# Distance attention: DVE takes 768 instead of 512 columns of a step's last unit, and the sums' product and the inversions come a unit later

## The chip, the cores and the metric

The kernel runs on one core of one Trainium2 chip. The metric is the device time of one execution in microseconds (us); for the kernel before it is 2694.44 us, the median of three runs (2693.54 to 2696.85).

PE is TensorE (matrix products into PSUM), DVE is VectorE, ACT is ScalarE, POOL is GpSimd, SP is the queue that starts DMAs. Each engine runs its own list of instructions in order. An instruction waits for others only through semaphores: `wait_ge` ahead of it, `then_inc` on what it waits for.

## The reference

A small transformer of four layers on x of 2048 rows and 128 columns, float32, each with a layer norm ahead of it and its result added to x:

1. distance attention with 16 heads of 64 (the part that changes),
2. a feed-forward layer whose operands are rounded to 4-bit values in blocks of 16,
3. causal attention with rotary positions,
4. a layer that multiplies in the frequency domain.

In distance attention the weight of a key for a query falls with their distance:

```
d = sqrt(max(|q|^2 + |k|^2 - 2 q.k, 0))
W = (EPS + d) ** -2                    EPS = 1e-4
W = W / (EPS + sum of W over the keys)
A = G * (W @ V);  out = concat(A) @ W_out + b_out
```

## The kernel before, in words

The heads are taken in 8 pairs, the queries in 4 blocks of 512. A pair and a block make a **step** (32 steps). In a step the 2048 keys are taken in 16 **units** of 128 keys. A unit is a tile `weights[:, u % 24, :]` of 128 keys by 1024 columns: 512 queries of the first head, then 512 of the second. The ring holds 24 units.

The road of a unit:

- PE, `distances`: four matrix products into one of two PSUM buffers `scores` (L551, L552).
- DVE, `clip` (L771): times -2 and max with 0, from PSUM into the ring. It waits until the unit that lay 24 before in the ring is used up (`mixing`, `summed`).
- ACT, in batches of 16 units, one step's: square roots (L614) of 8, 4 and 4 units, and then, in two spans of 8 units, Ln with EPS as bias (L623) and Exp with scale -2 (L625). So (EPS + d) ** -2 is made as exp(-2 ln(EPS + d)). A table load stands ahead of the roots (L608) and of the logarithms (L615). The third root waits for the clip of the step's unit 15.
- PE, `mix` (L569), 23 units behind `distances`: values times weights into `mixed`.
- POOL (L665, L669): the sum of the units of a step into `sums`, 15 additions.

**The halved unit.** In steps 1 to 27 (`HALVED`) ACT leaves out the last 512 columns of the step's unit 15 in the second span, and DVE makes them, in the function `half`: part 0 adds EPS in place (L780), parts 1 to 4 are inverses of 128 columns each (L784), part 5 squares (L787), each behind the one ahead through the semaphore `half_chain`. Part 5 raises `halved`, for which POOL's sum of unit 15 (L658) and PE's mix of unit 15 (L561) wait.

**The end of a step.** When POOL's sum is complete, PE multiplies it with ones (piece "D", function `total`, L495). Then DVE adds EPS (`denominator`, L794), inverts in four pieces of 128 columns (`invert`, L801), and multiplies with `mixed` and the gate (`apply_gate`, L806 and L809); PE projects out (piece "O", L506) and DVE adds it to x (`add_out`, L852).

**The order.** PE and DVE both walk through the units in the same double loop, step s and unit c. In each unit PE makes the distances of unit c, the mix of 23 units before, and then at most one piece out of `pieces_of(s)`: projections and squared norms of the coming keys (K, NK) and queries (Q, NQ), values (V), the gate's projection (G), D and O. DVE makes the clip of unit c and then what belongs to the pieces of units c - 2, c - 1 and c. These places are written by hand. Thus D of step s - 2 stands in unit 4 of step s, the denominator in unit 4, the inversions in units 5, 6, 9 and 11, the gate in 12; parts 0 to 4 of `half` of step s - 1 stand in units 9, 13, 13, 14, 15 of step s, and part 5 in unit 2 of step s + 1. Nothing on PE in unit 5 begins before D of unit 4 is issued, and PE can be at most two units ahead of the clips, as there are two PSUM buffers of scores.

Of the kernel before, what the change touches and what calls it, by code (L numbers as in the profile page):

```python
# [16 lines left out]
P = 128  # L17
# [5 lines left out]
QB = 512  # L23
# [77 lines left out]
def distance_attention(nc, ctx, x, xnT, constants, x_in, pairs_in, pairs_out, table_in, k_store, fp4_in, fp4_out, next_moments):  # L101
# [6 lines left out]
    def sb(name, shape, dt=F32):  # L108
        return ctx.enter_context(nc.sbuf_tensor(f"da_{name}", shape, dt))
# [4 lines left out]
    def sem(name):  # L114
        return ctx.enter_context(nc.semaphore(f"da_{name}"))
# [5 lines left out]
    RING = 24  # L121
# [4 lines left out]
    SPANS = {4: (4,), 8: (4, 4), 16: (8, 8)}  # L126
    LAST_SPANS = (4, 4, 4, 2, 2)
    HALVED = range(1, STEPS - 4)

    head_w = sb("head_w", [P, 2, PW])  # L130
    table = sb("table", [P, PAIR_TABLE])
# [5 lines left out]
    weights = sb("weights", [P, RING, 2 * QB])  # L137
# [28 lines left out]
    half_chain = sem("half_chain")  # L166
# [49 lines left out]
    add_k, keep_k = table[:, 2 * P:2 * P + 1], table[:, 2 * P + 1:2 * P + 2]  # L216
    add_q, keep_q = table[:, 2 * P + 2:2 * P + 3], table[:, 2 * P + 3:2 * P + 4]
    K_STORES, K_LOADS, Q_MOVES, RDEN_PIECES = 8, 4, 8, 4
    INVERT_AT = (5, 6, 9, 11)
    FP4_PARTS = 10  # L220
    FP4_SHAPES = ((CHUNK, CHUNKS * E), (CHUNK, CHUNKS * E), (P, INNER))
    FP4_LEVEL = 3
# [7 lines left out]
    def pieces_of(s):  # L230

        if s == STEPS:
            return {4: ("D", s - 2), 5: ("G", s - 2), 9: ("G", s - 1), 10: ("O", s - 2)}
        if s == STEPS + 1:
            return {6: ("D", s - 2), 7: ("O", s - 2)}
        if s == 0:
            return {2: ("K", 0, 2), 4: ("NK", 0, 2), 6: ("K", 0, 3), 8: ("NK", 0, 3), 9: ("V", 0, 0), 10: ("Q", 1),
                    11: ("V", 0, 1), 12: ("V", 0, 2), 13: ("NQ", 1), 14: ("V", 0, 3)}
        if s == 1:
            return {0: ("K", 1, 0), 2: ("NK", 1, 0), 5: ("K", 1, 1), 7: ("NK", 1, 1), 9: ("Q", 2), 11: ("NQ", 2),  # L240
                    13: ("V", 1, 0), 14: ("V", 1, 1)}
        p, j = divmod(s, BLOCKS)
        found = {4: ("D", s - 2), 11: ("G", s - 2), 13: ("O", s - 2)}
        if p + 1 < PAIRS:
            found[0], found[2], found[14] = ("K", p + 1, j), ("NK", p + 1, j), ("V", p + 1, j)
        if s + 1 < STEPS:
            found[6], found[9] = ("Q", s + 1), ("NQ", s + 1)
        return found
# [8 lines left out]
    def half_of(u):  # L257

        t, c = divmod(u, UNITS)
        return t - HALVED[0] + 1 if c == UNITS - 1 and t in HALVED else None  # L260

# [9 lines left out]
    for s in range(STEPS + 2):  # L271
        for c in range(UNITS):
            if c in pieces_of(s):
                side_at[pieces_of(s)[c]] = len(side_at)

    def bank_of(piece):
        return side_at[piece] % 2, side_at[piece] // 2
# [317 lines left out]
    @block.scalar  # L595
    def _(act):
        act.preload_act_table_set(SQRT_SET)
        for b in range(BLOCKS):
            act.wait_ge(have_moments, 4 * b + 4)
            act.activation(std[:, 4 * b:4 * b + 4], moments[:, 4 * b:4 * b + 4, 1], ACT.Sqrt,  # L600
                           bias=ln_eps).then_inc(have_std, 1)
            act.wait_ge(have_flipped, 4 * b + 4)
            act.activation(xnT[:, b * QB:(b + 1) * QB], mixed[:, b % 2, :], ACT.Copy).then_inc(have_xnT, 1)
        act.wait_ge(primed, 1)
        spans = first = 0
        for batch in BATCHES:
            if first:
                act.preload_act_table_set(SQRT_SET)  # L608
            u = first
            for root in ROOTS[batch]:  # L610
                w = weights[:, u % RING:u % RING + root, :]
                u += root
                act.wait_ge(clipped, u)
                act.activation(w, w, ACT.Sqrt).then_inc(rooted, root)  # L614
            act.preload_act_table_set(LOG_EXP_SET)  # L615
            for span in LAST_SPANS if first + batch == TOTAL else SPANS[batch]:
                w = weights[:, first % RING:first % RING + span, :].rearrange("p s q -> p (s q)")
                first += span
                if half_of(first - 1):
                    w = w[:, 0:span * 2 * QB - QB]  # L620
                spans += 1
                act.wait_ge(rooted, first)
                act.activation(w, w, ACT.Ln, bias=eps[:, 0:1]).then_inc(logged, 1)  # L623
                act.wait_ge(logged, spans)
                act.activation(w, w, ACT.Exp, scale=-2.0).then_inc(weighed, span)  # L625
        bank, n = bank_of(("D", LAST))
        o_bank, o_n = bank_of(("O", LAST - 1))
        act.wait_ge(side_full[bank], n + 1)
        act.wait_ge(side_full[o_bank], o_n + 1)
        act.activation(scaled[:, :], side[:, bank, :], ACT.Ln, bias=eps[:, 0:1]).then_inc(last_logged, 1)  # L630
        act.wait_ge(last_logged, 1)
        act.activation(scaled[:, :], scaled[:, :], ACT.Exp, scale=-1.0).then_inc(last_inverted, 1)
# [39 lines left out]
    def _(dve):  # L672
# [62 lines left out]
        def queries_rest(s):  # L735
            out, free = wait_full(("Q", s))
            full, square, top, rest, _ = scratch_of(("Q", s))
            dve.wait_ge(q_copied, s + 1)
            dve.scalar_tensor_tensor(square, out, bias(s // BLOCKS, OFF_BQ), full, ALU.add,
                                     ALU.mult).then_inc(q_squared, 1)  # L740
            dve.wait_ge(q_rounded, s + 1)
            dve.scalar_tensor_tensor(rest, out, bias(s // BLOCKS, OFF_BQ), top.bitcast(F32), ALU.add,
                                     ALU.subtract).then_inc(free, 1)
# [20 lines left out]
        def clip(g):  # L764
            dve.wait_ge(scored, g + 1)
            if g == SCRATCH_FROM:
                dve.wait_ge(q_loaded[0], 16 * Q_MOVES)
            if g >= RING:
                dve.wait_ge(mixing, g - RING + 1)
                dve.wait_ge(summed, g - RING + 1)  # L770
            dve.tensor_scalar(weights[:, g % RING, :], scores[:, g % 2, :], -2.0, 0.0,  # L771
                              ALU.mult, ALU.max).then_inc(clipped, 1)

        def half(t, part):

            u = (t + 1) * UNITS - 1
            w = weights[:, u % RING, QB:2 * QB]
            if part == 0:
                dve.wait_ge(rooted, u + 1)
                dve.tensor_scalar(w, w, EPS, None, ALU.add).then_inc(half_chain, 1)  # L780
            elif part < 5:
                dve.wait_ge(half_chain, 5 * (t - HALVED[0]) + 1)
                cols = w[:, (part - 1) * P:part * P]
                dve.reciprocal(cols, cols).then_inc(half_chain, 1)  # L784
            else:
                dve.wait_ge(half_chain, 5 * (t - HALVED[0]) + 5)
                dve.tensor_tensor(w, w, w, ALU.mult).then_inc(halved, 1)  # L787

        def denominator(t):
# [131 lines left out]
        for s in range(STEPS + 2):  # L921
            pieces = pieces_of(s)
            for c in range(UNITS):
                if s < STEPS:
                    clip(s * UNITS + c)
                kind, *at = pieces.get(c - 2, (None,))
                if kind == "Q":
                    queries_rest(*at)
                kind, *at = pieces.get(c - 1, (None,))
                if kind == "K":  # L930
                    keys_rest(*at)
                elif kind == "Q":
                    queries_high(*at)
                elif kind == "NK":
                    rank_four(("NK", *at), add_k, keep_k)
                elif kind == "NQ":
                    rank_four(("NQ", *at), add_q, keep_q)
                elif kind == "V":
                    value(*at)
                kind, *at = pieces.get(c, (None,))  # L940
                if kind == "K":
                    keys_high(*at)
                if s - 1 in HALVED:
                    for part in {9: (0,), 13: (1, 2), 14: (3,), 15: (4,)}.get(c, ()):
                        half(s - 1, part)
                if s - 2 in HALVED and c == 2:
                    half(s - 2, 5)
                if s == FP4_STEP and c >= 9 or FP4_STEP < s < STEPS and c not in (4, 10, 12, 14):
                    quantise_some(1)
                if 2 <= s <= STEPS:  # L950
                    if c == 4:
                        denominator(s - 2)
                    if c in INVERT_AT:
                        invert(s - 2, INVERT_AT.index(c))
                    if c == 12:
                        apply_gate(s - 2)
                    if c == 14:
                        add_out(s - 2)
# [1219 lines left out]
```

## Time and profile before

| | |
|---|---|
| median of three runs | 2694.44 us |
| the profiled execution | 2687.78 us, its span 2686.1 us |
| PE busy | 2422.8 us (90%) |
| DVE busy | 1996.3 us (74%) |
| ACT busy | 1858.9 us (69%) |
| POOL busy | 1832.9 us (68%) |

The shares are means over four layers with different limits. The page's 40 slices show it: ACT is busy nine tenths or more in slices 3 to 22 and two to four tenths after that. The distance attention is the first stretch of these, up to about 1497 us, where its last Exp ends.

### The profile page before, as it was taken

Reading aid. Unit: us, or ns where it says so; the run is one execution under the profiler, and the core shown is the slowest. Engines: PE = TensorE matmul, PEld = TensorE weight load, DVE = VectorE, ACT = ScalarE, POOL = GpSimd, SP = SyncE. Lnnn points to the kernel's source line nnn. Section 1 sums busy time; section 2 is a strip of 40 time slices with the busy share of each in tenths; the row PEclk is TensorE's granted clock in tenths of the full one; section 3 lists DMA queues with packets and bytes.
Section 4 is the critical chain, followed back from the end, with each engine's and each line's share of the span. In section 5 each row is a group of like instructions: output and inputs, shape, how many; then the busy total and the mean of one; then the engine's idle time right before and its main releaser. Section 6 shows DMA issues by size and latency. Waiting matters only on the chain. (4 is left out here: it accounts for less than half of the span.)

```text
span 2686.1 us, 28441 instructions
## 1 busy us (share of the span) xinstructions
PE 2422.8 (90%) x9604; PEld 1158.6 (43%) x9604; DVE 1996.3 (74%) x2978; ACT 1858.9 (69%) x1199; POOL 1832.9 (68%) x933
## 2 busy tenths in 40 slices
PE   5889999999999999999897666889999999999996
PEld 3434444443434343434332353445555555545453
DVE  7789988898989898988796763666666666666652
ACT  4799999999999999999999421233343443434343
POOL 2497888787878787878788331356766676666674
PEclk8999999999999999999898776899999999999998
DMA  4222131221211312212010022222122222122200
GB/s 105 50 65 59 42 84 36 54 72 39 78 47 42 84 39 52 72 42 81 21 25 8 9 61 48 71 53 66 37 71 54 60 49 60 47 56 49 58 15 21
DMA packets 87169, 139.90 MB, mean 52 GB/s; under 512 B 15106, under 2 KB 22658, under 8 KB 87026
## 3 DMA queue, kind: packets, MB, share of 16 engines
q1 hardware_dynamic: 87026, 138.09, 20.7%
q8 instruction: 77, 1.26, 0.2%
q14 instruction: 66, 0.54, 0.1%
HBM read 34.60 MB, written 24.07 MB: 22 GB/s over the span
## 5 line engine op out<-in xcount | busy, mean ns | idle before, releaser
L669 POOL TENSOR_TENSOR da_sums<-da_sums,da_weights 128x1024 f32<-128x1024 f32 x442 | 1068.5, 2417 | 65.5 <-ACT da_weights L625 17.5
L1767 ACT ACTIVATE ca_weights<-ca_scores 128x512 f32<-128x512 f32 (+3 forms) x640 | 307.5, 532 | 582.0 <-PE ca_scores L1725 565.9
L771 DVE TENSOR_SCALAR da_weights<-da_scores 128x1024 f32<-128x1024 f32 x512 | 618.0, 1208 | 94.3 <-PE da_scores L552 91.8
L1881 POOL TENSOR_TENSOR ca_sums<-ca_sums,ca_weights 128x1024 f32<-128x1024 f32 (+3 forms) x264 | 521.5, 1975 | 110.6 <-ACT ca_weights L1767 93.8
L569 PE MATMUL da_mixed<-da_weights,da_values 128*64 128x512 f32 x2048 | 558.1, 627 | 1.5 <-ACT da_weights L625 1.3
L551 PE MATMUL da_scores<-da_q_high,da_k_both 128*128 128x512 f32 x1024 | 509.7, 498 | 11.3 <-DVE da_weights L771 5.2
L614 ACT ACTIVATE da_weights<-da_weights 128x4096 f32<-128x4096 f32 (+1 forms) x97 | 451.2, 4706 | 22.6 <-DVE da_weights L771 22.2
L623 ACT ACTIVATE da_weights<-da_weights,da_eps 128x8192 f32<-128x8192 f32 (+2 forms) x69 | 445.9, 6462 | 0.4
L625 ACT ACTIVATE da_weights<-da_weights 128x8192 f32<-128x8192 f32 (+2 forms) x69 | 440.1, 6378 | 6.6 <-ACT da_weights L623 0.4
L552 PE MATMUL da_scores<-da_q_low,da_k_both 128*128 128x512 f32 x1024 | 412.3, 403 | 0.0
L551 PEld LDWEIGHTS da_scores<-da_q_high,da_k_both 128*128 128x128 f32 x1024 | 196.7, 192 | 321.7 <-issue 250.8
L1939 DVE TENSOR_REDUCE ca_maxima<-ca_found 128x1 f32<-128x512 f32 x384 | 252.9, 686 | 91.5 <-PE ca_found L1652 89.0
L1740 PE MATMUL ca_mixed<-ca_weights,ca_values 128*64 128x512 f32 (+3 forms) x1280 | 306.5, 557 | 6.6 <-POOL ca_weights L1859 4.3
L1652 PE MATMUL ca_found<-ca_k_both,ca_q_high 128*128 128x512 f32 (+3 forms) x640 | 249.6, 451 | 24.1 <-DMA ca_q_high<-ca_top 16.9
L1723 PE MATMUL ca_scores<-ca_q_high,ca_k_both 128*128 128x512 f32 (+3 forms) x640 | 252.8, 400 | 13.4 <-DMA ca_q_low<-ca_aux 13.3
L665 POOL TENSOR_TENSOR da_sums<-da_weights 128x1024 f32<-128x1024 f32 x32 | 76.5, 2391 | 238.9 <-issue 186.2
L1725 PE MATMUL ca_scores<-ca_q_low,ca_k_both 128*128 128x512 f32 (+3 forms) x640 | 233.2, 369 | 0.0
L552 PEld LDWEIGHTS da_scores<-da_q_low,da_k_both 128*128 128x128 f32 x1024 | 197.9, 193 | 60.6 <-issue 36.3
L569 PEld LDWEIGHTS da_mixed<-da_weights,da_values 128*64 128x64 f32 x2048 | 104.3, 136 | 198.6 <-issue 195.0
L1652 PEld LDWEIGHTS ca_found<-ca_k_both,ca_q_high 128*128 128x128 f32 x640 | 116.8, 195 | 161.4 <-DVE ca_maxima L1939 65.7
L1878 POOL TENSOR_TENSOR ca_sums<-ca_weights 128x1024 f32<-128x1024 f32 x24 | 57.2, 2381 | 187.4 <-ACT ca_weights L1767 151.8
L1628 PE MATMUL ca_side<-xnT,ca_head_w 128*128 128x512 f32 x256 | 142.1, 654 | 27.3 <-DVE ca_outputs L1950 14.6
(192 smaller groups left out, 2736.1 us busy)
## 6 DMA issues: line engine op xcount, KB each, us to landing
ca_k_both<-ca_top SPq DMA_DIRECT2D x128, 128.0 KB, 2.4
ca_q_high<-ca_top SPq DMA_DIRECT2D x128, 128.0 KB, 2.4
da_q_high<-da_top SPq DMA_DIRECT2D x124, 128.0 KB
k_store<-da_top SPq DMA_DIRECT2D x112, 128.0 KB
da_k_both<-k_store SPq DMA_DIRECT2D x28, 512.0 KB
ca_k_both<-ca_rest SPq DMA_DIRECT2D x64, 128.0 KB, 2.4
ca_q_low<-ca_rest SPq DMA_DIRECT2D x64, 128.0 KB, 2.4
da_q_low<-da_rest SPq DMA_DIRECT2D x62, 128.0 KB
```

The costliest lines, as they stand in the source:

```text
L551: pe.matmul(out, k_both[:, half, 0, keys], q_high[:, s % 2, half, :], start=True, stop=False)
L552: last = pe.matmul(out, k_both[:, half, 1, keys], q_low[:, s % 2, half, :], start=False, stop=True)
L569: last = pe.matmul(mixed[rows, t % 2, :], values[:, p % 2, c, rows], weights[:, u % RING, half * QB:(half + 1) * QB], start=c == 0, stop=c ...
L614: act.activation(w, w, ACT.Sqrt).then_inc(rooted, root)
L623: act.activation(w, w, ACT.Ln, bias=eps[:, 0:1]).then_inc(logged, 1)
L625: act.activation(w, w, ACT.Exp, scale=-2.0).then_inc(weighed, span)
L669: pool.tensor_tensor(total, total, weights[:, u % RING, :], ALU.add).then_inc(summed, 1)
L771: dve.tensor_scalar(weights[:, g % RING, :], scores[:, g % 2, :], -2.0, 0.0, ALU.mult, ALU.max).then_inc(clipped, 1)
L1652: pe.matmul(out[:, 0:many * P], q_high[:, t % SLOTS, h, i * P:(i + 1) * P], k_both[:, p % 2, h, 0, at * P:(at + many) * P], start=True, st ...
L1740: last = pe.matmul(mixed[rows, c0:QB], values[:, p % 2, u, rows], weights[:, g % RING, h, c0:QB], start=u == 0, stop=u == 4 * j + 3)
L1767: act.activation(weights[:, g % RING, h, c0:QB], scores[:, k % BANKS, c0:QB], ACT.Exp, scale=SCALE).then_inc(weighed, 1)
L1881: pool.tensor_tensor(total, total, new, ALU.add).then_inc(summed, 1)
```

## The change

DVE makes the last 768 columns of the halved unit instead of 512 (`DVE_COLUMNS`), ACT accordingly 256 fewer in the second span. So `half` has six inverses instead of four, and eight parts instead of six. Parts 0 to 4 stay where they are; parts 5 and 6 (the two new inverses) take the squaring's old place in unit 2 of the next step, and the squaring, now part 7, goes to unit 4. D goes from unit 4 to unit 5, the denominator too, and the inversions from 5, 6, 9, 11 to 6, 9, 11, 12. In unit 12 the last inversion stands ahead of `apply_gate`.

```diff
+    DVE_COLUMNS = 6 * P
-    INVERT_AT = (5, 6, 9, 11)
+    INVERT_AT = (6, 9, 11, 12)
-        found = {4: ("D", s - 2), 11: ("G", s - 2), 13: ("O", s - 2)}
+        found = {5: ("D", s - 2), 11: ("G", s - 2), 13: ("O", s - 2)}
                 if half_of(first - 1):
-                    w = w[:, 0:span * 2 * QB - QB]
+                    w = w[:, 0:span * 2 * QB - DVE_COLUMNS]
-            w = weights[:, u % RING, QB:2 * QB]
+            w = weights[:, u % RING, 2 * QB - DVE_COLUMNS:2 * QB]
             if part == 0:
                 dve.wait_ge(rooted, u + 1)
                 dve.tensor_scalar(w, w, EPS, None, ALU.add).then_inc(half_chain, 1)
-            elif part < 5:
-                dve.wait_ge(half_chain, 5 * (t - HALVED[0]) + 1)
+            elif part < 7:
+                dve.wait_ge(half_chain, 7 * (t - HALVED[0]) + 1)
                 cols = w[:, (part - 1) * P:part * P]
                 dve.reciprocal(cols, cols).then_inc(half_chain, 1)
             else:
-                dve.wait_ge(half_chain, 5 * (t - HALVED[0]) + 5)
+                dve.wait_ge(half_chain, 7 * (t - HALVED[0]) + 7)
                 dve.tensor_tensor(w, w, w, ALU.mult).then_inc(halved, 1)
                 if s - 1 in HALVED:
                     for part in {9: (0,), 13: (1, 2), 14: (3,), 15: (4,)}.get(c, ()):
                         half(s - 1, part)
-                if s - 2 in HALVED and c == 2:
-                    half(s - 2, 5)
+                if s - 2 in HALVED:
+                    for part in {2: (5, 6), 4: (7,)}.get(c, ()):
+                        half(s - 2, part)
                 if 2 <= s <= STEPS:
-                    if c == 4:
+                    if c == 5:
                         denominator(s - 2)
```

## Rows read from the trace of the kernel before

**Rows 1.** Table of stretches: busy time of each engine, then granted clock, DMA share.

```profile
228.43:1335.75 1107.32, 1044.60 (x3923) 447.71 (x3924) 979.31 (x1060) 1100.59 (x226) 902.89 (x375) 0.98 0.21 55
...
745.26:789.52 44.26, 41.26 (x159) 17.84 (x158) 39.47 (x44) 44.02 (x10) 36.17 (x16) 1.00 0.16 37
```

**Rows 2.** Timeline of ACT, one step: start us, us, line, out<-in, count [idle before <-releaser].

```profile
745.22 7.13 ACT L623 ACTIVATE da_weights<-da_weights,da_eps 128x8192 f32<-128x8192 f32 x1
752.45 7.04 ACT L625 ACTIVATE da_weights<-da_weights 128x8192 f32<-128x8192 f32 x1
759.39 6.68 ACT L623 ACTIVATE da_weights<-da_weights,da_eps 128x7680 f32<-128x7680 f32 x1
766.17 6.62 ACT L625 ACTIVATE da_weights<-da_weights 128x7680 f32<-128x7680 f32 x1
```

**Rows 3.** Timeline of POOL, near the start and in the step shown.

```profile
217.77 2.39 POOL L669 TENSOR_TENSOR da_sums<-da_sums,da_weights 128x1024 f32<-128x1024 f32 x1 [3.39 <-DVE da_weights L787]
...
745.18 7.70 POOL L669 TENSOR_TENSOR da_sums<-da_sums,da_weights 128x1024 f32<-128x1024 f32 x3
759.62 2.39 POOL L665 TENSOR_TENSOR da_sums<-da_weights 128x1024 f32<-128x1024 f32 x1 [6.74 <-issue]
...
764.56 2.38 POOL L669 TENSOR_TENSOR da_sums<-da_sums,da_weights 128x1024 f32<-128x1024 f32 x1
```

**Rows 4.** Timeline of DVE in the step shown: units 3 to 15.

```profile
748.04 1.21 DVE L771 TENSOR_SCALAR da_weights<-da_scores 128x1024 f32<-128x1024 f32 x1
...
750.61 1.22 DVE L771 TENSOR_SCALAR da_weights<-da_scores 128x1024 f32<-128x1024 f32 x1
754.14 0.69 DVE L794 TENSOR_SCALAR da_scaled<-da_side 128x512 f32<-128x512 f32 x1 [2.31 <-PE da_side L495]
...
756.42 0.94 DVE L801 RECIPROCAL da_scaled<-da_scaled 128x128 f32<-128x128 f32 x1
...
760.40 1.22 DVE L771 TENSOR_SCALAR da_weights<-da_scores 128x1024 f32<-128x1024 f32 x1 [0.91 <-PE da_scores L552]
761.54 0.74 DVE L732 TENSOR_SCALAR da_full<-da_side,da_head_w 128x512 f32<-128x512 f32 x1
...
766.44 0.78 DVE L780 TENSOR_SCALAR da_weights<-da_weights 128x512 f32<-128x512 f32 x1
...
776.54 1.75 DVE L784 RECIPROCAL da_weights<-da_weights 128x128 f32<-128x128 f32 x2
778.22 1.16 DVE L771 TENSOR_SCALAR da_weights<-da_scores 128x1024 f32<-128x1024 f32 x1
...
781.01 1.23 DVE L771 TENSOR_SCALAR da_weights<-da_scores 128x1024 f32<-128x1024 f32 x1 [0.23 <-PE da_scores L552]
```

**Rows 5.** Timeline of PE in the step shown: D, unit 6, unit 7.

```profile
753.03 1.08 PE L495 MATMUL da_side<-da_sums,da_ones 128*64 128x512 f32 x4 [3.00 <-POOL da_sums L669]
...
756.18 0.50 PE L551 MATMUL da_scores<-da_q_high,da_k_both 128*128 128x512 f32 x1
...
758.87 0.80 PE L551 MATMUL da_scores<-da_q_high,da_k_both 128*128 128x512 f32 x1
```

**Rows 6.** Timeline of ACT near the start: a third root, and the Exp after it.

```profile
209.22 3.62 ACT L614 ACTIVATE da_weights<-da_weights 128x4096 f32<-128x4096 f32 x1 [4.23 <-DVE da_weights L771]
...
221.38 7.04 ACT L625 ACTIVATE da_weights<-da_weights 128x8192 f32<-128x8192 f32 x1
```

**Rows 7.** Timeline of DVE near the start, in a step in which DVE doesn't wait.

```profile
192.85 1.91 DVE L780 TENSOR_SCALAR da_weights<-da_weights 128x512 f32<-128x512 f32 x1
...
207.91 1.23 DVE L771 TENSOR_SCALAR da_weights<-da_scores 128x1024 f32<-128x1024 f32 x1
...
217.01 0.69 DVE L787 TENSOR_TENSOR da_weights<-da_weights 128x512 f32<-128x512 f32 x1
```

**Rows 8.** The two lines by source: duration ns min/median/max, first and last start.

```profile
L780 DVE TENSOR_SCALAR da_weights<-da_weights x27: 496/784/1912, 142.7 to 1301.0; 128x512 f32<-128x512 f32 x27
...
L787 DVE TENSOR_TENSOR da_weights<-da_weights x27: 684/2233/2890, 166.5 to 1322.2; 128x512 f32<-128x512 f32 x27
```

## The prediction

> **What bounds the kernel now.** I read the table of stretches first. In the 25 steps of the distance attention that look alike (POOL's first sum of one step to the next, 228.43 to 1335.75 us) the core spends 1107.32 us, 44.29 a step, and ACT is busy for 1100.59 of them; one step alone shows ACT 44.02 of 44.26, PE 41.26, DVE 39.47, POOL 36.17, at a granted clock of 1.00 [rows 1]. So ACT sets the pace: a step is a root, a logarithm and an exponential over 16 units. The timeline of ACT shows the change's aim: a span of 8192 columns takes 7.13 (Ln) and 7.04 (Exp), one of 7680 takes 6.68 and 6.62 [rows 2].
>
> But the other engines follow close. I write E for the end of a step's first Exp: 752.45 + 7.04 = 759.49 [rows 2]; POOL starts its sums 0.13 later [rows 3]. What one reads next is DVE's timeline, as each unit's work stands between two clips (L771) [rows 4]: it waits 2.31 us for the sums' product D in unit 4 and 0.91 in unit 7, and is nearly dense elsewhere. PE waits 3.00 for D, and D for POOL [rows 5]. Last, ACT's third root waits for DVE's clip of unit 15; where DVE was late (one step at the start) the root began 1.31 us after that clip's start, at 209.22, and the Exp that ends the cycle was over at 221.38 + 7.04 = 228.42: 20.51 us from clip 15 to the next E [rows 6, 7]. In the usual step clip 15 begins at 781.01, E + 21.5 [rows 4]; the third root would need it at E + 23.7 (44.26 less 20.51), so 2.2 us are to spare.
>
> **One effect that decides.** Two DVE instructions read only SBUF in a way that collides with POOL's sums. The +EPS (L780, 512 columns) lasts 0.496 to 1.912 us, the squaring (L787) 0.684 to 2.890 [rows 8]. With POOL idle the squaring took 0.69 (POOL sat 3.39 us waiting for it, and began 0.07 after its end) [rows 3, 7]. In the shown step a sum begins at 764.56; the +EPS issues at 766.44 and ends at 767.22 [rows 3, 4], that is, it ran its 0.496 from 766.72, 2.16 after the sum began. So such an instruction waits for a running sum to let go. The sums come every 2.47 ((764.56 - 759.62)/2), so "openings" come at E + 7.23 (third sum), E + 9.70 (fourth), E + 12.2 (fifth). Today the +EPS arrives at E + 6.95 and takes the first of these. The 1.912 of [rows 8] shows an arrival past one, in a step near the start [rows 7].
>
> The Trainium skill, "SBUF — State Buffer", section "Who interferes with whom", says that DVE and GpSimd share one port pair, and that whoever issues first holds it for the whole instruction while the other blocks fully. The blocking agrees with the trace, the length not quite: by the page a sum would let go at its recorded end (2.39), by the row at 2.16. By the page each opening is 0.23 later, and the sum below would be 25 x 0.23 = 6 us longer (an estimate); I go by the row.
>
> **The change, part by part (27 halved steps).**
>
> ACT's last span loses 256 columns more. By the two lengths that is half of (7.13 - 6.68) + (7.04 - 6.62): 0.43 us a step. ACT alone would need 44.29 - 0.43 = 43.86.
>
> DVE +EPS, 768 columns: 512 took 0.496; 256 more at the same cost per column would be +0.25, at no cost 0. I take +0.13 (it runs at half the per-column time of the one-column instructions: clip 1024 in 1.23 against 512-column ones near 0.75): 0.63 unhindered, up to 2.2 more behind a sum.
>
> DVE inverses: two more of 128 columns, in unit 2. A pair takes 1.75 and the next starts 0.07 before its end: +1.68 [rows 4].
>
> DVE squaring, 768 columns, moved from unit 2 to unit 4. Ends: 0.69 (nothing for the columns) and 3.16 (2.89 + 0.27, behind a sum). In unit 4 POOL is through with unit 14 and waits for this very result, so the way is open: 0.94 (0.69 plus half of 0.5, the 1024-column clip less a 512-column instruction). It thus costs DVE 1.3 less than today's median of 2.2 [rows 8], and this is cover that I count on.
>
> The new wait: POOL's sum of unit 15 now stands behind that squaring; behind the sum stands D on PE; behind D the distances of unit 6 on PE and denominator() on DVE, and behind that every DVE instruction. Before, POOL's rhythm from E set D (POOL busy up to 752.88, D at 753.03 [rows 3, 5]); the 6.74 us in which POOL idles still cover the later sum for POOL itself.
>
> D, the denominator and the inversions a unit later: as many instructions as before, no DMA moves, and the pieces keep their order in the side banks. D's wait on PE is not removed but has a new cause. The inversion in unit 12 now stands just ahead of apply_gate, which needs it: +1.0 between unit 9 and unit 15 (0.94 and the wait on it, 0.06 estimated; between 0.9 and 1.1), given back in unit 5, where it doesn't help since DVE waits for D there.
>
> **The sums.** From D's start to the +EPS: D 1.05, PE's unit 6 2.69 (756.18 to 758.87), scores of unit 7 after 1.53 (758.87 to 760.40), then DVE's units 7 and 8 and clip 9, 6.04 (760.40 to 766.44): 11.3 [rows 4, 5]. DVE's own way, denominator, clip 6, inversion, is shorter (some 4.4 against 5.3).
> From an opening to clip 15: 0.63, then the dense run from the end of a +EPS, 192.85 + 1.91, to clip 15 at 207.91: 13.15, plus the inversion 1.0: 14.78 [rows 7].
> From clip 15 to D: 9.10 to the old place of the squaring (207.91 to 217.01), inverses 1.68, unit 3 2.57 (748.04 to 750.61), clip 4 1.13, squaring 0.94, to POOL 0.07, its sum 2.39, to PE 0.15: 18.03 [rows 3, 4, 7].
>
> Loop through DVE, POOL and PE with nothing in the way of the +EPS: 11.3 + 14.78 + 18.03 = 44.1 us. Loop through an opening and ACT: opening + 14.78 + 20.51, so 42.5 with the third sum's, 45.0 with the fourth's.
>
> Which opening? If the +EPS had gone at E + 7.23, D would come at E + 40.04 and the next +EPS at E + 51.34, 7.48 after an E that comes 43.86 later: it misses the third by 0.25 and is held until 9.70. From then on ACT waits for clip 15 (9.70 + 14.78 + 1.31 = 25.8 against 24.6 when its third root could start), a step lasts 45.0, D comes at E + 42.5, and the next +EPS arrives 53.8 - 45.0 = 8.8 after its E: 1.6 too late for the third opening, 0.9 early for the fourth. It holds itself there. The first steps today already show such late arrivals, so I expect it from the fourth step on.
>
> Cost: (45.0 - 44.29) x 25 = +18 to +19 us. The start (today DVE makes ACT wait 4.23 there [rows 6]) and the last four steps, which have no halved unit of their own, I set to nothing, within 3 us either way. The profiled execution (2687.78, span 2686.1, so 1.7 around it) becomes 2706; the median of the runs stands 6.7 above it, so 2694.44 + 18.6 = 2713. That is slower by 0.7%; a measurement of this kernel tells about 0.2% (5.4 us) from no change.
>
> **Rivals.**
> (a) ACT's saving comes through: the third opening is caught in every step, a step takes 43.86, 25 x 0.43 = 11 us less: 2683. For it: the miss is 0.25 us, and the wait for K's projection inside the 9.10 (about 0.4) may go as PE runs ahead. Against it: it must also be so from the first step, since the late state holds itself. It decides at E + 7.23. 0.17.
> (b) The longer +EPS doesn't collide, or meets no sum: the DVE loop of 44.1 rules, 0.15 x 25 = 4 us less: 2691. Against: the +EPS of the shown step and the two ends of its times fit the openings. 0.13.
> (c) The path is 0.9 us longer than I sum (a wait of DVE for scores in units 9 to 15, or a squaring that does meet a sum): the +EPS misses the fourth opening too, a step takes 47.5, 25 x 3.2 = +81: 2775. 0.04.
> Forecast: 0.66.
>
> **Range.** The forecast's own spread is 2704 to 2724 (opening 0.2, inversion and columns 0.2, ends 3 us). It is stretched down over rival (b) to the edge of (a), and up a little: 2684 to 2726 leaves out most of (a), (c) and the tails. Faster by over 0.2% is (a): 0.17; within it (b): 0.13; slower the forecast and (c): 0.70.
>
> **What would show it.** Right: ACT idle about 1.2 us before its third root, released by the clip; +EPS near 1.5 us, ending some 10.3 after E; squaring at 0.94 with POOL idle before unit 15's sum, released by it; a step of 45.0. Wrong: ACT still dense at 43.9 (a); +EPS at 0.63 and a step of 44.1 (b); +EPS over 2 us and 47.5 (c); a squaring of 2 us or more breaks the second term.

## The result, and the profile after

The changed kernel takes 2757.39 us (median of four runs, 2756.81 to 2765.43) where the kernel before takes 2693.99: a ratio of 1.0242, 95% interval 1.022 to 1.0263. It is slower by 63 us. The prediction was 2713 with a range of 2684 to 2726; the sign was right, the size (19 us) less than a third of the measured one, and the time lies outside the range.

The profiled execution took 2756.85 us (span 2755.1). The table of stretches shows that the halved steps carry nearly all of it. First the 25 steps from POOL's first sum to POOL's first sum (the stretch that [rows 1] gives with 1107.32 us), then four single steps, then pieces of two of them. The columns are the stretch, its length, busy time of PE, PEld, DVE, ACT and POOL, granted clock, DMA share and GB/s.

```profile
227.97:1403.94 1175.97, 1068.76 (x3941) 460.49 (x3937) 1023.78 (x1114) 1092.12 (x226) 899.64 (x375) 0.97 0.20 52
227.97:273.06 45.09, 41.45 (x162) 17.84 (x158) 40.53 (x46) 43.69 (x10) 36.06 (x15) 1.00 0.16 36
318.14:367.24 49.10, 44.51 (x157) 18.78 (x157) 41.56 (x45) 43.68 (x10) 35.90 (x15) 0.92 0.22 55
367.24:414.82 47.58, 42.94 (x160) 18.47 (x159) 41.47 (x46) 43.70 (x10) 36.02 (x15) 0.97 0.31 85
462.38:511.46 49.08, 44.44 (x165) 19.64 (x163) 42.08 (x46) 43.70 (x10) 35.93 (x15) 0.95 0.16 36
410.00:412.00 2.00, 0.00 (x0) 0.00 (x0) 0.68 (x1) 2.00 (x1) 1.98 (x1) 1.00 0.00 0
412.00:414.00 2.00, 1.88 (x5) 0.35 (x5) 0.02 (x1) 2.00 (x1) 0.00 (x0) 0.58 0.00 0
414.00:416.00 2.00, 2.00 (x6) 1.21 (x8) 0.73 (x2) 2.00 (x2) 1.18 (x1) 0.57 0.00 0
416.00:418.00 2.00, 2.00 (x7) 0.71 (x6) 2.00 (x2) 2.00 (x1) 1.92 (x2) 1.00 0.00 0
```

The stretch grew by 1175.97 - 1107.32 = 68.65 us, the whole profiled execution by 69.07. The steps fall into three lengths: 8 of the 25 took 45.1, 9 took 47.5, 7 took 49.1 (one at the end 43.8). They come in a nearly fixed order: 45.1, 45.1, 49.1, 47.5, 47.5, 49.1, and again. ACT, busy 44.02 of 44.26 before, is busy 43.7 in the four steps shown: it did get most of its 0.43 us back (1100.59 - 1092.12 = 8.47 over the stretch, 0.34 a step), and then stands still.

The steps of 45.1 are the predicted ones. DVE's timeline of such a step, and of one of 47.5; E is 0.13 before POOL's first sum, so 272.93 and 414.69:

```profile
275.60 1.23 DVE L772 TENSOR_SCALAR da_weights<-da_scores 128x1024 f32<-128x1024 f32 x1 [0.90 <-PE da_scores L553]
...
281.64 1.72 DVE L781 TENSOR_SCALAR da_weights<-da_weights 128x768 f32<-128x768 f32 x1
...
297.50 1.23 DVE L772 TENSOR_SCALAR da_weights<-da_scores 128x1024 f32<-128x1024 f32 x1
...
413.98 0.69 DVE L795 TENSOR_SCALAR da_scaled<-da_side 128x512 f32<-128x512 f32 x1 [3.31 <-PE da_side L496]
...
418.94 1.23 DVE L772 TENSOR_SCALAR da_weights<-da_scores 128x1024 f32<-128x1024 f32 x1 [0.92 <-PE da_scores L553]
...
424.99 2.60 DVE L781 TENSOR_SCALAR da_weights<-da_weights 128x768 f32<-128x768 f32 x1
```

In the first the +EPS (L781) is issued at E + 8.71 (forecast 8.8) and is held 1.1 us until the fourth sum's opening; clip 15 stands at E + 24.57 (forecast 24.5). In the second the +EPS comes at E + 10.30. The opening that the first one met was at E + 9.9 (281.64 + 1.72, less the 0.55 that a +EPS takes when nothing holds it, in e4 below), so it is 0.4 too late and is held until the fifth. What made it late stands in PE's timeline (time, length, line, and in brackets the wait before):

```profile
270.37 1.08 PE L496 MATMUL da_side<-da_sums,da_ones 128*64 128x512 f32 x4 [2.42 <-POOL da_sums L670]
...
412.12 1.82 PE L496 MATMUL da_side<-da_sums,da_ones 128*64 128x512 f32 x4 [2.42 <-POOL da_sums L670]
...
484.16 2.04 PE L507 MATMUL da_side<-da_head_o,da_scaled 128*128 128x128 f32 x8 [2.22 <-DVE da_scaled L810]
```

Both times PE had waited 2.42 us for the sum, doing nothing. The second time D took 1.82 instead of 1.08, and the granted clock in the table above is 0.58 and 0.57 in 412 to 416 and 1.00 before and after: PE's clock stood at the lower of its two levels (1.2 instead of 2.4 GHz) for D and the first part of unit 6. From D's start to clip 7 it is then 418.94 - 412.12 = 6.82 instead of 5.23 (270.37 to 275.60). Such a start, 6.7 to 6.8, stands in all 16 steps of 47.5 and 49.1, and 5.2 in all 8 of 45.1. In 4 of the 16, D itself still takes 1.08 and the clock falls just behind it; there unit 6's mix (L570) takes 1.80 to 1.98 instead of 1.08:

```profile
272.50 1.08 PE L570 MATMUL da_mixed<-da_weights,da_values 128*64 128x512 f32 x4
...
315.45 1.08 PE L496 MATMUL da_side<-da_sums,da_ones 128*64 128x512 f32 x4 [2.44 <-POOL da_sums L670]
...
318.24 1.98 PE L570 MATMUL da_mixed<-da_weights,da_values 128*64 128x512 f32 x4
```

In the 7 steps of 49.1 the clock falls once more in the same step: PE waits for the gate (L810), O (L507) takes 1.37 to 2.05 us instead of the 1.13 of the other steps, and clips 14 and 15 wait for scores. The Trainium skill describes a drop of this kind in "TensorE: Matmul & The Clock Gate", section "HAM oscillation — how this bites in real kernels": in the kernel that it measures, the work between two waits is shorter than the wait, each wait lets the clock drop, and the next products start slow. The rows here agree that the products behind a wait can start slow. They differ in that PE is busy for 41.45 of 45.09 us in a step, and in that a wait of the same length leaves the clock up in 8 of the 24 steps.

ACT's timeline gives the price at the end of the chain: the span of 7424 columns costs 6.48 and 6.40 (6.68 and 6.62 in [rows 2]), and the third root waits for DVE's clip 1.15 us in a step of 45.1 (forecast 1.2), 3.64 in one of 47.5, 5.13 in one of 49.1.

```profile
298.82 3.62 ACT L615 ACTIVATE da_weights<-da_weights 128x4096 f32<-128x4096 f32 x1 [1.15 <-DVE da_weights L772]
...
414.59 6.48 ACT L624 ACTIVATE da_weights<-da_weights,da_eps 128x7424 f32<-128x7424 f32 x1
421.16 6.40 ACT L626 ACTIVATE da_weights<-da_weights 128x7424 f32<-128x7424 f32 x1
...
443.06 3.62 ACT L615 ACTIVATE da_weights<-da_weights 128x4096 f32<-128x4096 f32 x1 [3.64 <-DVE da_weights L772]
...
492.12 3.62 ACT L615 ACTIVATE da_weights<-da_weights 128x4096 f32<-128x4096 f32 x1 [5.13 <-DVE da_weights L772]
```

The two lines by source, which answer to [rows 8], and POOL's sum of unit 15, which answers to [rows 3]:

```profile
L781 DVE TENSOR_SCALAR da_weights<-da_weights x27: 986/2598/2693, 143.8 to 1366.2; 128x768 f32<-128x768 f32 x27
L788 DVE TENSOR_TENSOR da_weights<-da_weights x27: 946/947/2818, 173.9 to 1393.0; 128x768 f32<-128x768 f32 x27
```

```profile
267.86 2.36 POOL L670 TENSOR_TENSOR da_sums<-da_sums,da_weights 128x1024 f32<-128x1024 f32 x1 [4.98 <-DVE da_weights L788]
273.06 2.38 POOL L666 TENSOR_TENSOR da_sums<-da_weights 128x1024 f32<-128x1024 f32 x1 [2.84 <-issue]
```

The squaring takes the 0.94 forecast, with POOL standing idle 4.98 us for it in a step of 45.1; the +EPS has a median of 2.6 us, most of it waiting.

### The profile page after: what moved, and what is told of

The parts are those of the page before. It is cut to its first block and busy times, and to the rows that moved or that the text cites. A ratio compares the mean times of both kernels' runs of the same rounds, so it can differ in the third digit from the quotient of the medians.

```text
span 2755.1 us, 28495 instructions
## 1 busy us (share of the span) xinstructions
PE 2444.4 (89%) x9604; PEld 1171.1 (43%) x9604; DVE 2044.3 (74%) x3032; ACT 1849.3 (67%) x1199; POOL 1828.8 (66%) x933
## 5 line engine op out<-in xcount | busy, mean ns | idle before, releaser
L570 PE MATMUL da_mixed<-da_weights,da_values 128*64 128x512 f32 x2048 | 557.2, 625 | 6.0 <-ACT da_weights L626 5.9
L552 PE MATMUL da_scores<-da_q_high,da_k_both 128*128 128x512 f32 x1024 | 518.5, 506 | 13.2 <-DVE da_weights L772 7.1
L624 ACT ACTIVATE da_weights<-da_weights,da_eps 128x8192 f32<-128x8192 f32 (+2 forms) x69 | 440.1, 6378 | 0.4
L626 ACT ACTIVATE da_weights<-da_weights 128x8192 f32<-128x8192 f32 (+2 forms) x69 | 434.2, 6293 | 6.6 <-ACT da_weights L624 0.4
L553 PE MATMUL da_scores<-da_q_low,da_k_both 128*128 128x512 f32 x1024 | 418.0, 408 | 0.0
L1654 PE MATMUL ca_found<-ca_k_both,ca_q_high 128*128 128x512 f32 (+3 forms) x640 | 250.0, 452 | 24.5 <-DMA ca_q_high<-ca_top 17.7
L570 PEld LDWEIGHTS da_mixed<-da_weights,da_values 128*64 128x64 f32 x2048 | 104.3, 137 | 205.3 <-issue 194.9
```

Of the source, the lines that this page charges most:

```text
L552: pe.matmul(out, k_both[:, half, 0, keys], q_high[:, s % 2, half, :], start=True, stop=False)
L553: last = pe.matmul(out, k_both[:, half, 1, keys], q_low[:, s % 2, half, :], start=False, stop=True)
L570: last = pe.matmul(mixed[rows, t % 2, :], values[:, p % 2, c, rows], weights[:, u % RING, half * QB:(half + 1) * QB], start=c == 0, stop=c ...
L1654: pe.matmul(out[:, 0:many * P], q_high[:, t % SLOTS, h, i * P:(i + 1) * P], k_both[:, p % 2, h, 0, at * P:(at + many) * P], start=True, st ...
```

## The experiments

**Theory T.** Two things lengthen a step, both set off by the squaring in unit 4 standing ahead of D: the +EPS arrives when a sum of POOL runs and waits for the next opening, and PE, idle 2.4 us ahead of D, often goes on at the lower clock, which makes the +EPS miss one opening more. **Rival R1:** DVE just has too much work between two waits. **R2:** the inversion in unit 12, ahead of the gate, is the cause. **R3:** the move and the added columns don't go together, wherever the squaring stands. Each run is compared with runs of the kernel before on the same chip: 2690.5 for e1 to e4, 2690.3 for e6 to e9, 2689.8 for e10 and e11. The changed kernel was not run beside them. Where a run is set against its 2757, some 4 us of the difference go with the chip, as the kernel before took 2694 beside it.

**e1_fill: PE kept at work ahead of D, four products.**

```diff
             if t < LAST:
+                for _ in range(4):
+                    pe.matmul(out, sel_k, xnT[:, 0:QB], start=True, stop=True)
                 pe.wait_ge(summed, (t + 1) * UNITS)
```

> The changed kernel, with four extra matrix products (weights sel_k, 512 columns of xnT, into D's own bank, which D then overwrites) on PE ahead of D's wait, in every step but the last, so that PE is not idle there. Theory T (the +EPS is held until a sum lets go, and in many steps PE's clock falls to its lower level in the 2.4 us in which PE waits for D, so D and unit 6 are late and the +EPS misses the fourth sum's opening too): the clock stays up at D, every halved step takes 45.07 as the undisturbed ones of the changed kernel do, and the time is 2694 + 25 x 0.78 = 2713 (2708 to 2720). Rival R1 (DVE simply has too much work between two waits, whatever PE's clock does): 2757 as the changed kernel, or later. Rival R2 (the inversion in unit 12 makes the gate and O late, and that costs the time): 2757 too.

Measured 2726.57, ratio 1.0136 (1.012 to 1.0151). The clock is 1.00 over the whole stretch and the steps are all alike, 45.7 us. That is longer than 45.07, since the four products took 3.6 us and put D off by 1.1. R1 and R2 expected no gain; 31 us came back, 27 without what goes with the chip. T had said 2708 to 2720.

```profile
228.44:1370.55 1142.11, 1123.62 (x4144) 480.69 (x4142) 983.79 (x1115) 1092.47 (x226) 899.76 (x375) 1.00 0.21 53
```

**e6_fill2: the same with two products,** which end ahead of POOL's sum.

> The changed kernel with two instead of four extra products ahead of D's wait. With four they took 3.6 us and put D off by 1.1 (a step of 45.67 with no clock drop at all). Two take some 1.8 us of the 2.4 and end before POOL does. Theory T (held +EPS, and the clock that falls while PE waits for D): the clock stays up and D isn't put off: steps of 45.07, 2690.5 + 0.78 x 25 = 2710 (2706 to 2715). If two products are too little to keep the clock up: near 2757. Rival R1 (too much DVE work between the waits): 2757.

Measured 2709.24, ratio 1.0073 (1.0058 to 1.0088). This is the cleanest run of the study: DVE, ACT and POOL do what they do in the changed kernel, PE does more, and 48 us are gone, 44 without what goes with the chip. The 25 steps take 45.04 each, clock 1.00:

```profile
229.54:1355.50 1125.96, 1080.97 (x4046) 460.94 (x4044) 1010.48 (x1115) 1092.24 (x226) 900.39 (x376) 1.00 0.21 54
```

So the clock and what it sets off cost 47.04 - 45.04 = 2.0 us a step. And 2709 is what the prediction's sum had given, 2713 less the 3.7 us by which the kernel before was faster beside it.

**e2_no_eps: the +EPS taken away;** these 768 columns are then made without EPS.

```diff
             if part == 0:
-                dve.wait_ge(rooted, u + 1)
-                dve.tensor_scalar(w, w, EPS, None, ALU.add).then_inc(half_chain, 1)
+                return
             elif part < 7:
-                dve.wait_ge(half_chain, 7 * (t - HALVED[0]) + 1)
+                if part == 1:
+                    dve.wait_ge(rooted, u + 1)
...
-                dve.wait_ge(half_chain, 7 * (t - HALVED[0]) + 7)
+                dve.wait_ge(half_chain, 6 * (t - HALVED[0]) + 6)
```

> The changed kernel without part 0 of half: EPS isn't added to the 768 columns, the first inverse waits for the root itself. Theory T: no opening has to be met, the loop through DVE, POOL and PE is 44.1 - 0.6 = 43.5 without a clock drop and some 1.4 longer in a step with one, so ACT (43.86) and the drops share the pace: 2683 to 2705. Rival R1: only the +EPS's own 0.63 goes, 27 x 0.63 = 17 us of the 63: 2740. Rival R2: the gate is as late as before, 2740 to 2757.

Measured 2716.56, ratio 1.0095 (1.0079 to 1.0111). More than T had said and far less than R1 and R2. Two of its steps, one at clock 0.99 and one at 0.94:

```profile
539.58:584.11 44.53, 41.40 (x160) 17.84 (x156) 38.76 (x44) 43.69 (x10) 35.80 (x15) 0.99 0.32 91
584.11:630.17 46.06, 42.93 (x157) 18.18 (x157) 39.19 (x44) 43.69 (x10) 35.78 (x15) 0.94 0.16 36
```

Nothing is held here, and still a step takes 44.5: the loop through DVE, POOL, PE and back is 44.5 even without the +EPS, not 43.5. DVE waits for scores in units 10 and 12 (0.28 and 0.46 us in this kernel), where my sum had it dense; a +EPS that is held hides these waits. A drop of the clock, in 12 of the 25 steps, costs 1.5 more.

**e9_fill2_eps8: both causes taken away,** two products ahead of D (as in e6), and the +EPS in unit 8:

```diff
-                    for part in {9: (0,), 13: (1, 2), 14: (3,), 15: (4,)}.get(c, ()):
+                    for part in {8: (0,), 13: (1, 2), 14: (3,), 15: (4,)}.get(c, ()):
```

> The changed kernel with both of theory T's causes taken away: two extra products ahead of D's wait, and the +EPS in unit 8. What is left is the loop DVE - POOL - PE - DVE, 44.5 a step as in the undisturbed steps without the +EPS: theory T 2690.5 + 0.2 x 25 = 2696 (2691 to 2702). If only the clock matters: 2710 as with two products alone. Rival R1: 2740 or more.

Measured 2691.29, ratio 1.0003 (0.9993 to 1.0012); 1110.46 us for the 25 steps, 44.42 each, clock 1.00:

```profile
227.88:1338.34 1110.46, 1080.52 (x4046) 460.94 (x4044) 984.38 (x1115) 1092.29 (x226) 902.49 (x375) 1.00 0.22 55
```

The +EPS comes at E + 7.5, takes 0.55 and is not held. All that the change lost is back, with all of its added DVE work in place: R1 falls as the cause of the loss. What it doesn't gain is ACT's 0.43, since the loop still takes 44.4.

**e3_later_only: the kernel before with only the move** (D and the denominator in 5, inversions in 6, 9, 11, 12).

```diff
-    INVERT_AT = (5, 6, 9, 11)
+    INVERT_AT = (6, 9, 11, 12)
-        found = {4: ("D", s - 2), 11: ("G", s - 2), 13: ("O", s - 2)}
+        found = {5: ("D", s - 2), 11: ("G", s - 2), 13: ("O", s - 2)}
...
-                    if c == 4:
+                    if c == 5:
                         denominator(s - 2)
```

> The kernel before with only the move: D, denominator and inversions a unit later (5; 6, 9, 11, 12), 512 columns, squaring in unit 2. Theory T: POOL, paced by ACT, still sets D; the +EPS still meets the third opening; 2694, within 5. Rival R2: the inversion in unit 12 delays clip 15 and O by 1 us and more a step: 2715 to 2757. Rival R1: as much DVE work as before, 2694.

Measured 2689.94, ratio 0.9993 (0.9984 to 1.0002). R2 falls: the inversion ahead of the gate costs nothing where there is slack.

**e4_columns_only: 768 columns, the move undone,** the squaring behind the two new inverses in unit 2, D in 4, inversions in 5, 6, 9, 11 (the lines that undo the move are left out here).

```diff
-                    for part in {2: (5, 6), 4: (7,)}.get(c, ()):
+                    for part in {2: (5, 6, 7)}.get(c, ()):
```

> The changed kernel with the move undone: 768 columns, D and denominator in unit 4, inversions in 5, 6, 9, 11, the squaring in unit 2 right behind the two added inverses. Theory T: the squaring ends a good 4 us earlier in the step, D no longer hangs on it by much, clip 15 comes 1.0 sooner behind an opening; a step is 9.70 + 13.78 + 20.51 = 44.0 with the fourth opening, ACT alone 43.86: 2683 to 2694. Rival R1 (the added 3 us of DVE work cost the time): 2740 to 2760. Rival R2: the time of before or 11 us less, as the move is undone: 2683 to 2694; e3 tells R2 from T.

Measured 2685.79, ratio 0.9983 (0.9973 to 0.9992): a small gain, as T's 44.0 a step says. 15 steps in a row, 625.60 to 1287.00, take 44.1, and the +EPS explains why not 43.8. Its median is 2.65 us: in these steps it arrives at E + 7.7, just behind an opening, and waits for the next.

```profile
L781 DVE TENSOR_SCALAR da_weights<-da_weights x27: 551/2650/2743, 142.7 to 1297.4; 128x768 f32<-128x768 f32 x27
```

**e8_columns_eps8: e4 with the +EPS in unit 8.**

> 768 columns, the move undone, squaring in unit 2 (the run e4_columns_only, 2686), and the +EPS in unit 8 instead of 9. In e4 the +EPS arrives at E + 7.5, just behind the third opening, and is held 2.1 us until the fourth: a step of 44.1. Theory T: in unit 8 it arrives at E + 6.6, is held 0.6 until the third, clip 15 comes 1.4 sooner, ACT isn't kept waiting: steps of 43.86, 2690.5 - 11 = 2680 (2676 to 2684). If openings don't matter: 2686 as e4.

Measured 2692.82, ratio 1.0008 (0.9998 to 1.0018): a miss. Most steps do take 43.82, but 8 of the 25, every second to fourth, are 1.4 to 2.1 us longer. The table shows the step ahead of one, the long one, and two stretches of 2 us at the end of the first: D with the wait ahead of it, and what follows.

```profile
584.82:628.63 43.81, 41.40 (x154) 17.85 (x153) 40.17 (x45) 43.57 (x10) 35.94 (x15) 0.96 0.16 37
628.63:673.85 45.22, 43.46 (x166) 18.52 (x165) 43.13 (x48) 43.70 (x10) 36.01 (x15) 1.00 0.17 39
622.00:624.00 2.00, 0.98 (x4) 0.33 (x4) 1.96 (x3) 2.00 (x1) 0.87 (x1) 0.66 0.01 4
624.00:626.00 2.00, 2.00 (x7) 0.89 (x4) 0.83 (x2) 2.00 (x1) 0.00 (x0) 0.50 0.03 8
```

The clock falls at the end of one step (D stands there) and the next one is long, as its +EPS comes late.

**e10_eps8_fill2: e8 with two products ahead of D,** to see whether it is the clock there too.

> The run e8_columns_eps8 (768 columns, move undone, squaring in unit 2, +EPS in unit 8; 2692.8 where 2680 was expected) with two extra products on PE ahead of D's wait, here in unit 4. In e8 most steps took 43.82, and every third to sixth took 45.2 to 46.0, in those PE's clock stood at its lower level around D. Theory T: with PE at work ahead of D the clock stays up, all steps take 43.82: 2680 (2676 to 2684). If e8's long steps have another cause (the squaring's or the +EPS's phase against the sums): 2693.

Measured 2679.39, ratio 0.9958 (0.9941 to 0.9974), 43.82 a step throughout, clock 1.00. It is the clock there too.

```profile
229.08:1324.64 1095.56, 1077.37 (x4032) 460.04 (x4033) 1028.61 (x1112) 1089.49 (x226) 900.58 (x376) 1.00 0.22 55
```

**e7_square_at_2: the changed kernel with only the squaring put back to unit 2** (the edit of e4's diff, and nothing else).

> The changed kernel with the squaring in unit 2, right behind the two added inverses; D, denominator and inversions stay a unit later. Theory T: the squaring is done some 4 us sooner, so ACT's and POOL's pace sets D again and not DVE; DVE no longer waits for D, PE's wait is shorter than 2.4 and its clock stays up, the +EPS meets the third opening: ACT's 43.86 a step, 2690.5 - 11 = 2680 (2676 to 2690). Rival R1 (the added DVE work): 2740 or more, as all of it is still there. Rival R3 (the move and the columns don't go together, wherever the squaring stands): 2720 to 2757.

Measured 2677.88, ratio 0.9956 (0.9941 to 0.9971): faster than both kernels, by 12 us and 80 us. Every step takes 43.82, which is ACT's own pace; only the last two D of the stretch wait for POOL at all (1.5 us), and the clock is 1.00.

```profile
226.52:1322.05 1095.53, 1026.97 (x3936) 444.99 (x3938) 1047.44 (x1113) 1089.47 (x226) 900.56 (x375) 1.00 0.22 56
```

So the columns and the move do go together, and R3 falls. The squaring itself is dearer there (median 2.82 us, held by a sum, against 0.95 in unit 4), and it doesn't matter.

**e11_square_at_3: the squaring in unit 3.**

```diff
-                    for part in {2: (5, 6), 4: (7,)}.get(c, ()):
+                    for part in {2: (5, 6), 3: (7,)}.get(c, ()):
```

> The changed kernel with the squaring in unit 3 (behind the NK piece's work) instead of 4. Theory T: the squaring ends a clip, 1.13 us, sooner, unless a sum holds it; the loop DVE - POOL - PE - DVE of 44.5 becomes 43.4, under ACT's 43.82. If the clock then stays up and the +EPS meets the third opening: 2680; if PE still waits for D over 2 us and the clock falls in some steps: up to 2715. The one place between 2678 (unit 2) and 2757 (unit 4). Rival R3 (only the place before the pieces of the next keys is good): 2740 to 2757.

Measured 2679.60, ratio 0.9961 (0.9947 to 0.9976), 43.82 a step, clock 1.00. One unit of 16 decides between a gain of 10 us and a loss of 63: the loop of 44.4 with the squaring in unit 4, less a clip (1.13), is 43.3 by this sum, under ACT's 43.8. The squaring takes 0.95 here as in unit 4, PE waits 1.3 us for D instead of 2.4, and the +EPS comes at E + 6.3 in most steps and takes the third opening.

```profile
228.35:1323.93 1095.58, 1033.25 (x3942) 444.71 (x3942) 1000.04 (x1114) 1089.51 (x226) 900.62 (x375) 1.00 0.22 56
```

**The loss by runs.** Per step over the 25: before 44.29; ACT alone with 768 columns 43.82 (e7); the loop through the squaring in unit 4 brings it to 44.42 (e9); the +EPS held until the fourth opening to 45.04 (e6); the clock to 47.04 (after). In us of the stretch: -12, +15, +16, +50, together the 69 by which it grew. The 50 are the clock with the openings that it makes the +EPS miss: without a +EPS (e2) a drop costs 1.5 us a step and not 2.4 or 4.0.

## Why the prediction was wrong

- **What bounds the kernel, and ACT's saving:** right. 43.82 measured in e7, 43.86 forecast.
- **The squaring:** right. 0.95 measured, 0.94 forecast, with POOL idle for it, and the new wait goes the way named: squaring, sum, D, denominator and unit 6.
- **The openings, and that the +EPS would be held at the fourth:** right where PE's clock stayed up. 8 steps of 45.1 in the changed kernel, and all but the last of the 25 in e6; 45.0 was forecast.
- **The loop of 44.1 with nothing in the way of the +EPS:** too short. e2 and e9 show 44.5 and 44.4. The failed part is "the dense run" from the +EPS to clip 15: it was taken from a step near the start [rows 7] in which the +EPS had been held. This left rival (b) priced 0.3 us a step too low; it didn't touch the forecast.
- **The step that failed: the first three terms of "From D's start to the +EPS", D 1.05, PE's unit 6 2.69 and the scores of unit 7 after 1.53.** All three were taken from a step in which PE's clock was at its upper level. In 16 of the 24 steps of 45 us and more it wasn't: 6.8 instead of 5.2, so the +EPS came at E + 10.3 instead of 8.7 and missed the opening at 9.9. Terms 1.6 us too small cost 2.4, as the openings lie some 2.5 apart, and in 7 steps a second drop at O cost 1.5 more. With the clock held up the forecast's sum comes out: e6.
- **Rival (c)** had the missed opening and its price (47.5 a step, +81), but other causes for the 0.9 us than PE's clock, and 0.04. One of these, DVE waiting for scores in units 9 to 15, does appear, in the 7 steps with the second drop; it lengthens them but is not why the +EPS misses the fourth opening. A margin of 0.9 us on a chain of fifteen terms is no 25 to 1.

It could have been read ahead of time. The same table of the kernel before, around one of its first steps, and D there:

```profile
264.00:266.00 2.00, 0.00 (x0) 0.00 (x0) 1.06 (x1) 1.91 (x2) 2.00 (x1) 1.00 0.03 8
266.00:268.00 2.00, 1.78 (x5) 0.65 (x6) 0.31 (x1) 2.00 (x1) 0.08 (x1) 0.71 0.00 0
268.00:270.00 2.00, 2.00 (x6) 1.05 (x7) 0.69 (x2) 2.00 (x1) 0.00 (x0) 0.50 0.00 0
```

```profile
266.22 1.43 PE L495 MATMUL da_side<-da_sums,da_ones 128*64 128x512 f32 x4 [3.52 <-POOL da_sums L669]
```

PE waits 3.52 for D, D takes 1.43 instead of 1.08, and the clock stands at 0.50. In the kernel before this costs little, as clip 15 has 2.2 us to spare: this step takes 44.26 like the others, and two later ones, in which D takes 1.97 and 1.98, take 44.77 and 44.63.

```profile
930.04 1.97 PE L495 MATMUL da_side<-da_sums,da_ones 128*64 128x512 f32 x4 [2.89 <-POOL da_sums L669]
```

Such drops are few there, though, and other steps show the same wait of 3 us with the clock up ([rows 5]); how often they would come in the changed kernel could not be read from them. I had read the clock only of the step I took my rows from, and had not asked what D's wait would do now that D is on the path that sets the end.

What stays open: why the clock falls in some steps and not in others after the same wait of 2.42 us, and why in that nearly fixed order. No run here was made to tell that.

## What to carry to other kernels

When a change puts an engine's result on the path that sets the end, take the durations on that path at both levels of PE's clock, and look in the whole trace, not in the one tidy step, for what a wait of PE does to them. Where a loop locks to another engine's instructions (here sums of 2.5 us), a lateness doesn't cost its own size but the whole distance to the next opening, so the forecast is a staircase, and the margin to its next edge is worth as much thought as the sum. And look for the cheap order first: the same work with the squaring two units earlier, where it is dearer by itself (2.82 against 0.95 us), was some 76 to 80 us faster (e7).

## What the runs showed of the hardware

- Two useless products of PE in a wait made the kernel 44 to 48 us faster (e6 against the changed kernel), and 13 us in another (e10 against e8): the granted clock was 1.00 with them, 0.97 and 0.98 without.
- An in-place tensor_scalar on DVE, SBUF to SBUF, took 0.496 us on 512 columns (the kernel before) and 0.55 on 768 (e1, e4, e9) when nothing held it, and up to 2.74 when a sum on POOL ran (e4); the two-input multiplication of 768 took 0.95 with POOL idle (the changed kernel) and up to 2.99 (e4). The inverses, 0.94 for 128 columns, showed no such spread (0.89 to 0.95 in every run).
